# First-stage normalisation: one tile of four and the shift moved to GpSimd, with the blank writes issued in between

**Profiler page.** The page is one execution under the profiler, slowest core; times in us unless marked ns, Lnnn a source line. Parts: engine busy times, 40 slices in busy tenths (PEclk is TensorE's granted clock), DMA queues, the critical chain, the costliest instruction groups (busy, mean ns, idle before and its releaser), DMA issues.

```text
span 1034.6 us, 16167 instructions
## 1 busy us (share of the span) xinstructions
PE 912.1 (88%) x4996; PEld 782.1 (76%) x4996; DVE 654.9 (63%) x1458; ACT 570.2 (55%) x944; POOL 236.9 (23%) x222
## 2 busy tenths in 40 slices
PE   5553869999999986999999999999999999999455
PEld 4453737889999985888888888888888888888344
DVE  5897957997667763455665666556556665545553
ACT  5886527652434442656666566656656665555233
POOL 1003025540444553011111212111111212111300
PEclk8776878999999986999999999999999999999766
DMA  5339986000211115122311330423123204000099
GB/s 172 105 112 264 233 258 212 23 8 1 102 67 64 58 52 159 52 57 73 81 35 58 85 86 20 109 81 75 25 79 99 85 25 124 11 1 19 12 372 348
DMA packets 58681, 100.89 MB, mean 98 GB/s; under 512 B 6438, under 2 KB 37466, under 8 KB 58488
## 3 DMA queue, kind: packets, MB, share of 16 engines
q1 hardware_dynamic: 38936, 50.91, 17.0%
q0 software_dynamic: 13664, 38.93, 13.3%
q10 hardware_dynamic: 6016, 10.29, 2.6%
HBM read 51.76 MB, written 53.47 MB: 102 GB/s over the span
## 4 chain that ended last, share of the span: by engine, by line
PE 74%; issue 10%; DMA 5%; DVE 4%; ACT 3%; POOL 2%; ACTq 1%; DVEq 0%; POOLq 0%; SPq 0%; PEldq 0%
PE banks L1206 24%; PE banks L1223 24%; PE banks L1169 6%; PE banks L1057 4%; PE banks L1120 3%; DMA y_in<-token_y 3%; PE banks L1170 3%; PE banks L1161 3%; PE banks L1190 2%; ACT work L511 2%; PE banks L1239 2%; DVE hi L808 2%; POOL slot_rows L430 1%; DVE lo L810 1%; PE banks L1112 1%
## 5 line engine op out<-in xcount | busy, mean ns | idle before, releaser
L1206 PE MATMUL banks<-x_hl,w_hl 128*128 128x480 f32 x1152 | 289.0, 386 | 0.1
L1223 PE MATMUL banks<-h_hl,w_hl 128*128 128x480 f32 x1152 | 282.2, 380 | 0.0
L972 DVE TENSOR_TENSOR h_hl<-h,h_hl 128x480 fp32r<-128x480 f32 x192 | 125.7, 655 | 218.1 <-ACT h L599 217.7
L1223 PEld LDWEIGHTS banks<-h_hl,w_hl 128*128 128x128 f32 x1152 | 216.2, 188 | 35.0
L598 ACT ACTIVATE h_hl<-banks,b12s 128x480 fp32r<-128x480 f32 x192 | 127.3, 663 | 196.3 <-PE banks L1206 192.4
L1206 PEld LDWEIGHTS banks<-x_hl,w_hl 128*128 128x128 f32 x1152 | 211.0, 188 | 32.4 <-ACT h L599 0.5
L460 POOL DMA_INDIRECT token_y<-y_rows,number x96 | 101.6, 1058 | 475.5 <-DVE y_rows L997 440.4
L599 ACT ACTIVATE h<-banks,b12s 128x480 f32<-128x480 f32 x192 | 125.7, 654 | 0.0
L449 POOL DMA_INDIRECT slot_rows<-ut,slot x72 | 74.9, 1040 | 100.3 <-DVE slot L931 83.9
L1169 PE MATMUL banks<-wv,fc 128*128 128x256 f32 x288 | 75.2, 384 | 0.0
L1049 PE MATMUL banks<-ident,work 128*128 128x128 f32 x288 | 50.4, 334 | 17.3 <-DVE work L752 9.5
(11 more groups left out here) (134 smaller groups left out, 1333.8 us busy)
## 6 DMA issues: line engine op xcount, KB each, us to landing
w_raw<-in_w SPq DMA_DIRECT2D x16, 1024.0 KB, 5.9
slot_rows<-ut POOLq DMA_DIRECT2D x8, 1590.0 KB, 36.2
rows<-slot_rows SPq DMA_DIRECT2D x24, 496.9 KB, 8.0
work<-in_x SPq DMA_DIRECT2D x18, 512.0 KB, 3.6
token_y<-ut POOLq DMA_DIRECT2D x6, 1536.0 KB, 18.9
y_in<-token_y SPq DMA_DIRECT2D x18, 512.0 KB, 12.5
out_dram<-planar ACTq DMA_DIRECT2D x18, 512.0 KB, 6.5
ut<-in_inv SPq DMA_DIRECT2D x18, 96.0 KB, 1.9
```

The source lines that it names most:

```text
L972: dve.tensor_tensor(part[:, 1, :], h32[f % 2][:, :], part[:, 0, :], ALU.subtract).then_inc(h_lo, 1)
L1206: last = pe.matmul(o, w1_hl[b][:, wp, u, f * P:(f + 1) * P], x_hl[m % 2][:, xp, u, :], start=n == 0, stop=n == 5)
L1223: last = pe.matmul(banks[:, 3 + u, 0:STEP], w2_hl[b][:, wp, f, u * P:(u + 1) * P], part[:, hp, :], start=f == 0 and wp + hp == 0, stop=f = ...
```

**Timings so far.**

| what | value |
| --- | --- |
| time, median of 3 runs | 1036.15 us (1034.02 to 1036.71) |
| the profiled execution's own time | 1036.39 us |
| its span | 1034.6 us |
| busy share of the span | PE 88%, PEld 76%, DVE 63%, ACT 55%, POOL 23% |
| busy in 11 to 75 us (64 us) | PE 39.40, DVE 54.88, ACT 53.76, POOL 0.00 us; granted clock 0.71; DMA share 0.37 |
| four normalisations of a chunk | first chunk starts at 11.96 us, last (18th) at 93.50 us |
| a 512 KB load of x, issue to landing | 3.6 us (median) |

**Reference program.**

```python
def _ln_c(v, eps=1e-6):
    m = jnp.mean(v, axis=1, keepdims=True)
    s = jnp.var(v, axis=1, keepdims=True)
    return (v - m) / jnp.sqrt(s + eps)

# one metaformer layer; x is 1 x 256 x 96 x 96 float32
x = x + _L0_conv_ref(_ln_c(x), Wq, bq, Wk, bk, Wv, bv)
t = _to_tokens(x)
t = t + _L0_ffn_ref(_ln_t(t), gate_w, gate_b, w1, b1, w2, b2)
x = _from_tokens(t, x)

# _L0_conv_ref: f = normalised x; q = floor(255 (|f| - min) / ptp) per channel,
#   a high-pass filter of q by FFT, a 1x1 convolution "query" of it, its maximum per
#   (channel, column), times a softmax over a batch of one (a factor of 1);
#   result: value + value * mask, value = 1x1 convolution of f
# _L0_ffn_ref: top-1 routing of 9216 tokens to 8 experts of capacity 1440,
#   two linear layers with a relu between (256 -> 1024 -> 256), scaled by the probability
```

**Patch.** In the first stage GpSimd takes over tile 0 of each chunk's normalisation (one `tensor_scalar`), and the shift, now in two operations (the negated mean, then times `rstd`); ScalarE normalises tiles 1 to 3. A semaphore `f_part` tells of GpSimd's tile; TensorE's turn back and VectorE's `rstd` wait for it as well. VectorE no longer forms the shift in this stage. The 8 blank writes to `slot_rows` are issued by GpSimd one after every second chunk, inside the same loop; the 6 to `token_y` follow the loop.

```diff
             pool.wait_ge(made, MADE)
-            pool.wait_ge(x_turned, NCH - 2)
-            for q in range(ROWS // P // BLANK):
-                pool.dma_start(slot_rows.rearrange("(p r) c -> p r c", p=P)[:, q * BLANK:(q + 1) * BLANK, :],
-                               blank[:, :, :].broadcast_to([P, BLANK, ROW])).then_inc(blanks, 16)
+            def x_offset(k, m, over):
+                pool.wait_ge(mv_done, k * CT + CT)
+                if past(k, 1):
+                    pool.wait_ge(shift_done, k)
+                pool.tensor_scalar(below[:, :], mv[m][:, :, 0], -1.0, None, ALU.mult).then_inc(lowered, 1)
+                pool.wait_ge(rstd_done, k + 1)
+                pool.wait_ge(lowered, k + 1)
+                if past(k, 2):
+                    pool.wait_ge(f_ready, k - 1)
+                pool.tensor_tensor(shift[m][:, :], below[:, :], rstd[m][:, :], ALU.mult).then_inc(shift_done, 1)
+
+            def x_part(k, m, over):
+                pool.wait_ge(shift_done, k + 1)
+                if past(k, 2):
+                    pool.wait_ge(f_turned, k - 1)
+                pool.tensor_scalar(work_jc[2 + m][:, 0, :], xt[:, bass.ds(k * CT, 1), :].rearrange("p j c -> p (j c)"),
+                                   rstd[m][:, 0:1], shift[m][:, 0:1], ALU.mult, ALU.add).then_inc(f_part, 1)
+
+            def blank_rows(k, m, over):
+                if k % 2 == 1 and k // 2 < ROWS // P // BLANK:
+                    q = k // 2
+                    pool.wait_ge(x_turned, 2 * q + 2)
+                    pool.dma_start(slot_rows.rearrange("(p r) c -> p r c", p=P)[:, q * BLANK:(q + 1) * BLANK, :],
+                                   blank[:, :, :].broadcast_to([P, BLANK, ROW])).then_inc(blanks, 16)
+
+            unrolled(NCH, 2, [(1, x_offset), (1, x_part), (1, blank_rows)])
             for q in range(NT // BLANK):
                 pool.dma_start(token_y.rearrange("(p r) c -> p r c", p=P)[:, q * BLANK:(q + 1) * BLANK, :],
                                blank[:, :, 0:C].broadcast_to([P, BLANK, C])).then_inc(blanks, 16)
...
-                normalise(k, m, lambda j: work_jc[2 + m][:, j, :]).then_inc(f_ready, 1)
+                normalise(k, m, lambda j: work_jc[2 + m][:, j, :], range(1, CT)).then_inc(f_ready, 1)
...
             def x_inverse(k, m, over):
+                if past(k, 2):
+                    dve.wait_ge(f_part, k - 1)
                 inverse(k, m, std_done, rstd_done, f_ready)
-
-            def x_offset(k, m, over):
-                offset(k, m, rstd_done, shift_done)
...
             pipeline(dve, NCH, 2, [(1, split_biases), (1, x_sums), (3, greatest), (1, x_gather), (3, smallest),
-                                   (1, x_inverse), (1, x_offset)])
+                                   (1, x_inverse)])
...
             def turn_f(k, m, over):
+                pe.wait_ge(f_part, k + 1)
                 pe.wait_ge(f_ready, k + 1)
```

More of the change, by code:

```diff
@@ L168, in program @@
         shift = [sb(f"shift{b}", [P, CT], F32, one) for b in range(2)]
+        below = sb("below", [P, CT], F32, one)
+        sb("below_gap", [P, 4], F32, one)
         eps = sb("eps", [P, 2], F32, one)
@@ L234, in program @@
         f_ready = sem("f_ready")
+        f_part = sem("f_part")
         f_turned = sem("f_turned")
@@ L237, in program @@
         ranged = sem("ranged")
+        lowered = sem("lowered")
         range_steps = sem("range_steps")
@@ L506, in deviation, with normalise @@
                 act.activation(std[b][:, :], mv[b][:, :, 1], ACT.Sqrt, bias=eps[:, n:n + 1]).then_inc(done, 1)
-            def normalise(k, b, tile):
-                for j in range(CT):
+            def normalise(k, b, tile, tiles):
+                for j in tiles:
                     last = act.activation(tile(j), xt[:, bass.ds(k * CT + j, 1), :].rearrange("p j c -> p (j c)"),
@@ L554, in u_normalised @@
                     hold(act, scattered[m % 3], over(3) * (16 * CT), held)
-                normalise(k, m % 2, lambda j: ut[:, m % 3 * CT + j, 0:C]).then_inc(u_ready, 1)
+                normalise(k, m % 2, lambda j: ut[:, m % 3 * CT + j, 0:C], range(CT)).then_inc(u_ready, 1)
             def keep_u(k, m, over):
```

**Effect.** The edit cost 0.79% of the run time.

The changed kernel took 1044.3 us (median of 9 runs, 1041.76 to 1045.44) against 1035.68 us for the kernel before in the same comparison: a ratio of 1.0079, 95% interval 1.0069 to 1.0090, so about 8 us slower. The profiled execution took 1044.62 us, with a span of 1042.9 us.

The account below looks back on a forecast made before the run. The prediction took a loop through ScalarE and TensorE to pace the first stage, with VectorE limiting next, and GpSimd's late writes to delay `power`. Gains of 5.1 + 3.9 = 9 us from 1036.15 us gave 1027 us, range 1019 to 1035 us.

Parts of the forecast that it names:

- the collision of writes and loads: First stage: blank writes fill the DMA queues while x is loaded; counted as no loss in the 1027 us.
- the strongest way to a slower time: First stage: loads of x slowed by blank writes to 8.3 us, 5.3 us a chunk, about 1041 us; slower 0.07.
- which two buffers cover: First stage: a 512 KB load of x among writes should need nearer 4 to 6 us, hidden by two buffers.
- one tile less on ScalarE: First stage: 0.52 us less in the ScalarE-TensorE loop, about 0.3 us a chunk gained, 17 x 0.3 = 5.1 us.
- VectorE limits then: First stage: with ScalarE's loop shortened, VectorE sets the pace, holding the gain to about 0.3 us a chunk.
- the floor of 4.43 us a round: First stage: VectorE's closest two rounds before the change stood 4.43 us apart, shift included; taken as its limit.
- GpSimd's tile hides beside ScalarE's three: First stage: GpSimd's 256 columns take an estimated 0.6 us against 1.5 us for ScalarE's three tiles.
- `power` starts 3.9 us earlier: Behind the first stage: the last six writes go out right after the loop; `power`, root, split and query start earlier.
- the forecast of 9 us: Whole kernel: total gain, 5.1 us from the first stage plus 3.9 us from the earlier `power`.

**Why the prediction was wrong.**

**The main cause.** The kernel became about 8 us slower because the eight writes to `slot_rows`, spread over the first stage, take DMA engine time from the loads of x. Two loads and a write need 10.6 to 10.8 us of all 16 engines, two chunks used to need 9.6 us, and the stage went to 10.9 us for two: its last normalisation starts 11.3 us later. With the writes spread in this way and all arithmetic left on ScalarE and VectorE, the kernel took 1044.9 us, as slow as the changed one (1044.3 us). With everything as in the changed kernel and only half the bytes of each write inside the loop, it took 1028.1 us.

**The step that failed.** The forecast of 1027 us put the collision of writes and loads at nothing. It had named it as the strongest way to a slower time, with 5.3 us a chunk and 1041 us, and then set it aside, with a chance of 0.07 for any slower time, because a 1242 KB load had once run at 150 GB/s among such writes, so that a 512 KB load would need 4 to 6 us, "which two buffers cover". That estimates the time of one load, and too low: loads took 7.6 us in the median, up to 10.9 us, instead of 3.6 us. And it never added up the time of the DMA engines. The rows for it were at hand before: a DMA share of 0.37 for the loads alone, and ten writes (16.2 MB) that kept the engines full for about 70 us, 7 us each, one to be fitted in every two chunks of 9.6 us. That is 0.37 + 7 / 9.6 = 1.1 of what there is. Over 1, more buffers could only put the wait off (this is argued; no run changed the buffers). The way to a slower time that the prediction set aside was right in form: load, turn, next load took 8.7 + 1.97 us and a little more for two chunks where it had 8.3 + 1.9 + 0.4 us, and the measured pace was 5.44 us a chunk. So the mechanism had been seen; what failed was the step that ruled it out.

**Forecast: one tile less on ScalarE saves about 0.3 us a round, 5.1 us in all. Right where nothing is in the way.** With GpSimd's tile and shift but the writes behind the loop, the rounds took 4.34 us, against 4.80 us in the trace of before and 4.62 us in another trace of the same untouched stage at a higher granted clock. That is 0.28 to 0.46 us a round, 4.8 to 7.8 us. Whether the tile taken from ScalarE or the shift taken from VectorE brought it was not separated. The reason given, that VectorE limits then, fits its 34.61 busy us of 37 us in that variant; the floor of 4.43 us a round does not, as some of its rounds there stood 3.9 us apart. In the changed kernel the saving is not to be had, as the loop that it shortens is no longer the one that sets the pace.

**Forecast: GpSimd's tile hides beside ScalarE's three. Right.** It took 0.55 us (estimate 0.6 us) against 1.57 us, and ScalarE never stood waiting for the shift after the first chunk.

**Forecast: with the eight writes out early, `power` starts 3.9 us earlier against the end of the stage, and what hangs on it too. Right for `power`, in part for the rest.** The distance from the last normalisation to `power` went from 59.3 to 55.7 us; 2.9 us of this reached the first query matmul. Two variants with the same fast first stage show that the start of `power` counts: where GpSimd stood until 154.8 us before it could issue its last writes, `power` started at 158.9 us and the kernel took 1043.1 us; where it was free, at 142.0 us and 1028.1 us.

**The sum.** Forecast was -5.1 - 3.9 = -9 us. It came out as +11.3 - 3.7 = +7.6 us at `power`, and as +8.3 us at the end of the traces. The variant with half the bytes in the loop has both gains, with the DMA engines at 80%, and stood 7 us below the kernel before (1028.1 against 1035.1 us). That this is near the forecast of 9 us is in part luck: its `power` started 10.8 us earlier, and TensorE then waited 3.5 us for a table of the wave stage.

**What to carry to other kernels.**

Before moving a transfer into a stage that loads, add up the DMA engines' time for one round: the share that the loads take now, and the new transfer's bytes at the rate that such transfers have in the trace. If that exceeds the round, the stage takes on the DMA time, and work that is "only issued" there lengthens every round by what is over. If it stays below, the same move can be a gain, as the half-size writes were. And a block of writes that stands in an engine's program ahead of its arithmetic should be read for two things: when the issuing engine comes free, and who waits for the writes.

**What the runs showed of the hardware.**

- GpSimd stood still after a fixed volume of writes, not a fixed number: after ten whole writes (8 x 1.628 + 2 x 1.573 = 16.2 MB) in the kernel before, in the changed one, in the one with only the writes spread and in the one with the writes behind the loop, and after sixteen half and two whole ones (16.2 MB again) with half bytes. It did so in the changed kernel although most of the eight had landed long before, and went on only when everything issued had landed (stands of 62.7, 10.4, 11.0, 59.3 and 30.0 us). What is counted, bytes or descriptors, no run tells apart.
- The writes are not equal. Those to `slot_rows`, with rows of 1060 bytes, cost 7.4 us of the engines for 1.628 MB in the first stage, 221 GB/s, and 7.2 us with no load beside them (kernel before, 104 to 116 us), 225 GB/s. Four to `token_y`, with rows of 1024 bytes, moved 6.29 MB in 0.821 x 23 = 18.9 us, 333 GB/s (changed kernel, 117 to 140 us). So the company of loads is not the cause; whether it is the row's length was not tested.
- A load issued at 42.01 us in the changed kernel, while a write of 1590 KB was under way, got no packets for 4 us (42 to 46 us, GpSimd's queue at 106 to 108%), then nearly all of them (106.6% against 2.6% from 48 to 50 us); the two queues took turns in long stretches.
